# TensorE's rest of the program in both branches of a condition, and another order of the work ahead of the edge counts

**Profiler page.** The page is one execution under the profiler, slowest core; times in us unless marked ns, Lnnn a source line. Parts: engine busy times, 40 slices in busy tenths (PEclk is TensorE's granted clock), DMA queues, the critical chain, the costliest instruction groups (busy, mean ns, idle before and its releaser), DMA issues.

```text
span 1745.6 us, 32330 instructions
## 1 busy us (share of the span) xinstructions
PE 1713.4 (98%) x11894; PEld 1512.9 (87%) x11894; DVE 1205.9 (69%) x2215; ACT 802.0 (46%) x1322; POOL 555.1 (32%) x887
## 2 busy tenths in 40 slices
PE   7999999999999999999999999999999999999998
PEld 6998788888999888889998888899988888999877
DVE  7996359447776866477877573677766835777686
ACT  4667332136666231256663412466644123666531
POOL 1002513402333723023337340133354401233473
PEclk9999999999999999999999999999999999999999
DMA  4003410311111303121112122112130312111221
GB/s 134 1 1 123 141 43 37 138 43 64 46 46 31 118 31 104 63 64 47 46 31 97 55 89 79 46 45 60 34 99 27 102 54 73 38 46 61 69 91 71
DMA packets 64714, 113.07 MB, mean 65 GB/s; under 512 B 15254, under 2 KB 25622, under 8 KB 64576
## 3 DMA queue, kind: packets, MB, share of 16 engines
q1 hardware_dynamic: 64576, 111.22, 19.3%
HBM read 89.19 MB, written 22.00 MB: 64 GB/s over the span
## 4 chain that ended last, share of the span: by engine, by line
PE 90%; DVE 4%; issue 2%; DMA 1%; SPq 1%; POOL 1%; DVEq 1%; ACT 0%; ACTq 0%; POOLq 0%
PE ps L1545 58%; PE ps L1605 15%; PE ps L1700 7%; PE ps L1495 4%; PE ps L1530 2%; PE ps L1632 2%; PE ps L1646 2%; DVE masked_s L1267 1%; DMA rep<-rec_dram 1%; DVE hot L1095 1%; SPq L514 1%; DVE pT L1251 0%; DVE x_low L1116 0%; DVE hot L1098 0%; DVE w L1420 0%
## 5 line engine op out<-in xcount | busy, mean ns | idle before, releaser
L1251 DVE TENSOR_TENSOR pT<-ps,pT 128x640 fp32r<-128x640 f32 (+1 forms) x320 | 243.9, 804 | 162.3 <-ACT pT L1009 162.2
L1545 PE MATMUL ps<-yT,w 128*128 128x512 f32 (+1 forms) x1728 | 330.0, 352 | 0.0
L1545 PEld LDWEIGHTS ps<-yT,w 128*128 128x128 f32 x1728 | 280.6, 189 | 44.8
L1009 ACT CAST pT<-ps 128x640 fp32r<-128x640 f32 (+1 forms) x320 | 202.5, 685 | 254.4 <-PE ps L1700 248.6
L1545 PE MATMUL ps<-kh,q_parts 128*128 128x512 f32 (+3 forms) x1440 | 310.5, 360 | 6.7 <-DVE small L1267 6.7
L1545 PEld LDWEIGHTS ps<-kh,q_parts 128*128 128x128 f32 (+1 forms) x1440 | 243.0, 186 | 53.1 <-issue 5.9
L1545 PE MATMUL ps<-w,kh 128*128 128x512 f32 (+1 forms) x960 | 235.3, 396 | 4.1 <-POOL kh L744 4.0
L1605 PE MATMUL ps<-pT,v 128*128 128x256 f32 (+3 forms) x1600 | 215.6, 281 | 0.0
L1545 PEld LDWEIGHTS ps<-w,kh 128*128 128x128 f32 (+1 forms) x960 | 173.7, 186 | 43.8 <-DVE y L1398 4.7
L946 ACT ACTIVATE s<-masked_s,small 128x1250 f32 (+1 forms) x156 | 211.3, 1354 | 0.0
L1605 PEld LDWEIGHTS ps<-pT,v 128*128 128x128 f32 (+1 forms) x1600 | 200.2, 190 | 0.0
(11 more groups left out here) (192 smaller groups left out, 2530.9 us busy)
## 6 DMA issues: line engine op xcount, KB each, us to landing
mask<-mask_dram SPq DMA_DIRECT2D x24, 640.0 KB, 5.1
x_spill<-x SPq DMA_DIRECT2D x36, 256.0 KB
x<-x_spill SPq DMA_DIRECT2D x36, 256.0 KB, 7.1
rep<-rec_dram SPq DMA_DIRECT2D x64, 128.0 KB, 3.3
w_raw<-in_L_gnn_m_w_dram SPq DMA_DIRECT2D x8, 1024.0 KB, 5.8
mask_y<-mask_dram SPq DMA_DIRECT2D x12, 640.0 KB, 5.2
mask_dram<-mask_out SPq DMA_DIRECT2D x10, 640.0 KB, 2.9
x<-in_x_dram SPq DMA_DIRECT2D x2, 2304.0 KB
```

The lines of the kernel that those rows point to most:

```text
L1009: nc.scalar.copy(pT[:, 0, turned_places(gh, half), k * P:k * P + R], turn_bank(half, R)).then_inc(p_high, 1)
L1251: nc.vector.tensor_tensor(pT[:, 1, places, k * P:k * P + R], turn_bank(half, R), pT[:, 0, places, k * P:k * P + R].bitcast(F32), ALU.subtr ...
L1545: mine = mm(to, left(a), right(b), start=first and n == 0, stop=final and n == 2)
```

**Timings so far.**

| | us |
|---|---|
| time, median of 3 runs | 1746.96 (1745.22 to 1748.32) |
| the profiled execution | 1747.33 |
| its span | 1745.6 |
| TensorE (PE) busy | 1713.4 (98%) |
| VectorE (DVE) busy | 1205.9 (69%) |
| ScalarE (ACT) busy | 802.0 (46%) |
| GpSimd (POOL) busy | 555.1 (32%) |
| chain that ended last | PE 90%, DVE 4%, issue 2% |

**Task.**

```python
    def _L0_gnn_ref(feat, W1, b1, W2, b2, eps, src, dst):
        msgs = feat[src]
        neigh = jax.ops.segment_sum(msgs, dst, num_segments=feat.shape[0])
        rst = (1.0 + eps[0]) * feat + neigh
        h = jnp.maximum(rst @ W1 + b1, 0.0)
        h = h @ W2 + b2
        return h + feat
...
    edge_index = jnp.stack([src, dst])
    x = _layernorm(x + _L0_gnn_ref(x, L0_gnn_W1, L0_gnn_b1, L0_gnn_W2, L0_gnn_b2, L0_gnn_eps, src, dst), axis=-1)
    x = _layernorm(x + _L1_gnn_ref(x, edge_index, node_vec1, ...), axis=-1)
    return x
```

**Modification.** Ahead of the counts: `x` comes in five pieces of two tiles each, and TensorE and ScalarE wait for the pieces. VectorE's part up to the table is rewritten: its first casts no longer wait for GpSimd's constants, the four reductions are not chained one behind another, the copies `span` and `tl` are gone (the transposes and the comparisons read `spans` and PSUM directly), the copies of `edge` and `minus_dst` move to ScalarE, and the bounds take fewer steps. TensorE turns four tiles of `x` instead of two ahead of the product of the bounds. Some of GpSimd's clears move behind its part of the table. A destination tile has at least two quads instead of one. At the sums: TensorE runs the high parts of the first two products, then their low parts. The whole rest of TensorE's program becomes a function, called in each of the two branches.

```diff
@@ -409,7 +410,11 @@
         EXACT = 4096
         CONSTS = 12
         QUADS_AT, BEFORE_AT = 2 ** 8, 2 ** 14
-        TILES_DONE = 13
+        TILES_DONE = 9
+        LEAST_QUADS = 2
+
+        def x_piece(n):
+            return x_in_s[n], 32 if n == NG - 1 else 16
 
         FIRST_LOAD, LATER_LOADS = range(0, 4, 4), range(4, NT, 4)
 
...
@@ -442,7 +447,11 @@
                 sp.dma_start(x[:, 0:NT - 1, :], x_in[0:(NT - 1) * P].rearrange("(t p) d -> p t d", p=P)).then_inc(s_, 16)
                 sp.dma_start(x[0:rows(NT - 1), NT - 1, :], x_in[(NT - 1) * P:N]).then_inc(s_, 16)
 
-            load_x(x_in_s)
+            for n in range(NG):
+                whole = min(2, NT - 1 - 2 * n)
+                sp.dma_start(x[:, 2 * n:2 * n + whole, :],
+                             x_in[2 * n * P:(2 * n + whole) * P].rearrange("(t p) d -> p t d", p=P)).then_inc(x_in_s[n], 16)
+            sp.dma_start(x[0:rows(NT - 1), NT - 1, :], x_in[(NT - 1) * P:N]).then_inc(x_in_s[NG - 1], 16)
             sp.dma_start(eps1[:], eps0.rearrange("(o n) -> o n", o=1).broadcast_to([P, 1])).then_inc(eps_in, 16)
             sp.dma_start(l0_bias[:], b1.rearrange("(m p) -> p m", p=P), allow_slow_non_contiguous=True).then_inc(eps_in, 16)
             sp.dma_start(w1_l0[:], W1.rearrange("(k p) n -> p k n", p=P)).then_inc(w1_in, 16)
...
@@ -631,11 +640,6 @@
                 nc.gpsimd.iota(freq[32 * n:32 * n + 32, 0:1].bitcast(I32), [[0, 1]], base=1, channel_multiplier=1).then_inc(freq_ready, 1)
             pool.wait_ge(freq_ready, QUARTERS - 1)
             nc.gpsimd.memset(four_groups[:], 0.0).then_inc(groups_clear, 1)
-            nc.gpsimd.memset(mask_consts[:, 0:1], 1e-12).then_inc(mask_consts_set, 1)
-            nc.gpsimd.memset(mask_consts[:, 1:2], NOTHING).then_inc(mask_consts_set, 1)
-            nc.gpsimd.memset(f_first[:], 0.0).then_inc(cond_clear, 1)
-            nc.gpsimd.memset(f_second[:], 0.0).then_inc(cond_clear, 1)
-            nc.gpsimd.memset(emb[:, 0, :], 0.0).then_inc(cond_clear, 1)
 
             def rstd_of(t, n):
 
...
@@ -679,6 +676,16 @@
             nc.gpsimd.tensor_tensor(two_of_four[:, 0, :], two_of_four[:, 1, :], two_of_four[:, 0, :], ALU.add).then_inc(group_step, 1)
             pool.wait_ge(group_step, 5)
             nc.gpsimd.tensor_copy(group_table[:, 0:3], two_of_four[:, 0, :]).then_inc(group_step, 1)
+            nc.gpsimd.memset(mask_consts[:, 0:1], 1e-12).then_inc(mask_consts_set, 1)
+            nc.gpsimd.memset(mask_consts[:, 1:2], NOTHING).then_inc(mask_consts_set, 1)
+            nc.gpsimd.memset(f_first[:], 0.0).then_inc(cond_clear, 1)
+            nc.gpsimd.memset(f_second[:], 0.0).then_inc(cond_clear, 1)
+            nc.gpsimd.memset(emb[:, 0, :], 0.0).then_inc(cond_clear, 1)
+            nc.gpsimd.memset(film_raw[:], 0.0).then_inc(padded, 1)
+
+            pool.wait_ge(padded, 1)
+            nc.gpsimd.affine_select(out=film_raw[0:32, 0:D], in_=film_raw[0:32, 0:D], compare_op=ALU.not_equal, fill=1.0,
+                                    base=-17, pattern=[[0, D]], channel_multiplier=1).then_inc(padded, 1)
             for k in range(KD):
                 pool.wait_ge(w1_high_done, k + 1)
                 nc.gpsimd.tensor_tensor(w1_low[:, k, :], w1_l0[:, k, :], w1_high[:, k, :].bitcast(F32),
...
@@ -814,9 +821,16 @@
                 nc.scalar.copy(xT[:, :, t * P:t * P + R],
                                ps[:, l0.bank["XT", t, 0], :].rearrange("p (k r) -> p k r", r=P)[:, :, 0:R]).then_inc(act_out, 1)
 
+            act.wait_ge(consts, 4)
+            act.wait_ge(idx_t, 1)
+            for a in range(2):
+                nc.scalar.copy(edge[:, a, 0:NE], ps[0:ET, a, 0:NE]).then_inc(edges_ready, 1)
+            act.wait_ge(edges_ready, 2)
+            nc.scalar.activation(minus_dst[:], edge[:, 1, :], ACT.Copy, scale=-1.0).then_inc(minus_dst_ready, 1)
             for t in range(6):
                 turned_x(t)
-            act.wait_ge(x_in_s, 32)
+            for n in range(NG):
+                act.wait_ge(*x_piece(n))
             act.wait_ge(tiles_s, TILES_DONE)
             act.wait_ge(minus_dst_ready, 1)
 
@@ -1034,45 +1048,34 @@
                 ins.then_inc(dv, 1)
                 dve.wait_ge(dv, step[0])
 
-            dve.wait_ge(consts, CONSTS)
             dve.wait_ge(idx_in, 64)
             for a in range(2):
                 nc.vector.tensor_copy(idx_f[:, 2 * a, :], idx_rows[:, 2 * a, :]).then_inc(tiles_s, 1)
                 nc.vector.tensor_copy(idx_f[0:NE - P, 2 * a + 1, :], idx_rows[0:NE - P, 2 * a + 1, :]).then_inc(tiles_s, 1)
             dve.wait_ge(tiles_s, 4)
             for a, R in ((0, P), (1, NE - P)):
-                chain(nc.vector.tensor_reduce(spans[0:R, 2 * a:2 * a + 1], idx_f[0:R, 2 + a, :], AX.X, ALU.min))
-                chain(nc.vector.tensor_reduce(spans[0:R, 2 * a + 1:2 * a + 2], idx_f[0:R, 2 + a, :], AX.X, ALU.max))
-                for n in (2 * a, 2 * a + 1):
-                    nc.vector.tensor_copy(span[0:R, n, :], spans[0:R, n:n + 1].broadcast_to([R, NT])).then_inc(tiles_s, 1)
-            dve.wait_ge(idx_t, 1)
-            nc.vector.tensor_copy(edge[:, 0, 0:NE], ps[0:ET, 0, 0:NE]).then_inc(tiles_s, 1)
-            nc.vector.tensor_copy(edge[:, 1, 0:NE], ps[0:ET, 1, 0:NE]).then_inc(tiles_s, 1)
-            for a in range(2):
-                nc.vector.tensor_copy(tl[:, a, :], ps[0:NT, 2 + a, 0:NE]).then_inc(tiles_s, 1)
-            dve.wait_ge(tiles_s, 10)
-            nc.vector.tensor_scalar(minus_dst[:], edge[:, 1, :], -1.0, None, ALU.mult).then_inc(minus_dst_ready, 1)
+                nc.vector.tensor_reduce(spans[0:R, 2 * a:2 * a + 1], idx_f[0:R, 2 + a, :], AX.X, ALU.min).then_inc(tiles_s, 1)
+                nc.vector.tensor_reduce(spans[0:R, 2 * a + 1:2 * a + 2], idx_f[0:R, 2 + a, :], AX.X, ALU.max).then_inc(tiles_s, 1)
+            dve.wait_ge(consts, CONSTS)
             chain(nc.vector.tensor_copy(tl_iota[:], tl_i32[:]))
+            nc.vector.tensor_scalar(tl_beyond[:], tl_iota[:], 1.0, 1.0 / 1024.0, ALU.add, ALU.mult)
             chain(nc.vector.tensor_copy(edge_of[:], edge_of_i[:]))
-            dve.wait_ge(tiles_s, 12)
-
-            nc.vector.tensor_scalar(rel[:, 0, :], tl[:, 1, :], edge_of[:, 0:1], None, ALU.is_ge)
-            chain(nc.vector.tensor_scalar(rel[:, 1, :], tl[:, 0, :], edge_of[:, 1:2], None, ALU.is_lt))
-            chain(nc.vector.tensor_tensor(rel[:, 0], rel[:, 0], rel[:, 1], ALU.mult))
-
-            chain(nc.vector.scalar_tensor_tensor(rel[:, 2], rel[:, 0], -1024.0, tl_iota[:], ALU.mult, ALU.add))
-            chain(nc.vector.scalar_tensor_tensor(rel[:, 1], tl_iota[:], 1.0, rel[:, 0], ALU.add, ALU.mult))
-            first_tile, beyond, some = bounds[:, 0:1], bounds[:, 1:2], bounds[:, 2:3]
-            chain(nc.vector.tensor_reduce(beyond, rel[:, 1], AX.X, ALU.max))
-            chain(nc.vector.tensor_reduce(first_tile, rel[:, 2], AX.X, ALU.min))
-
-            chain(nc.vector.tensor_scalar(some, first_tile, 0.0, 1024.0, ALU.is_lt, ALU.mult))
-            chain(nc.vector.tensor_tensor(first_tile, first_tile, some, ALU.add))
-            chain(nc.vector.tensor_scalar(beyond, beyond, 1.0, None, ALU.max))
-            chain(nc.vector.scalar_tensor_tensor(first_tile, beyond, -1.0, first_tile, ALU.add, ALU.min))
+            dve.wait_ge(idx_t, 2)
+
+            chain(nc.vector.tensor_scalar(rel[:, 0, :], ps[0:NT, 3, 0:NE], edge_of[:, 0:1], 1024.0, ALU.is_ge, ALU.mult))
+            chain(nc.vector.scalar_tensor_tensor(rel[:, 1, :], ps[0:NT, 2, 0:NE], edge_of[:, 1:2], rel[:, 0, :], ALU.is_lt, ALU.mult))
+
+            first_tile, beyond, before_end = bounds[:, 0:1], bounds[:, 1:2], bounds[:, 2:3]
+            nc.vector.tensor_tensor(rel[:, 0, :], rel[:, 1, :], tl_beyond[:], ALU.mult)
+            chain(nc.vector.tensor_tensor(rel[:, 2, :], tl_iota[:], rel[:, 1, :], ALU.subtract))
+            nc.vector.tensor_reduce(beyond, rel[:, 0, :], AX.X, ALU.max)
+            chain(nc.vector.tensor_reduce(before_end, rel[:, 2, :], AX.X, ALU.min))
+            nc.vector.tensor_scalar(beyond, beyond, 1.0, 1.5, ALU.max, ALU.add)
+            chain(nc.vector.tensor_scalar(before_end, before_end, 1024.0, None, ALU.add))
+            chain(nc.vector.scalar_tensor_tensor(first_tile, beyond, -2.5, before_end, ALU.add, ALU.min))
 
             chain(nc.vector.tensor_tensor(beyond, beyond, first_tile, ALU.subtract))
-            chain(nc.vector.tensor_scalar(beyond, beyond, 0.25, 0.375, ALU.mult, ALU.add))
+            chain(nc.vector.tensor_scalar(beyond, beyond, (LEAST_QUADS - 1) * HOT + 2.5, 1.0 / HOT, ALU.max, ALU.mult))
             nc.vector.tensor_scalar(beyond, beyond, ROUND, ROUND, ALU.add, ALU.subtract).then_inc(bounds_ready, 1)
 
             dve.wait_ge(bounds_turned, 1)
...
@@ -1086,6 +1089,7 @@
             chain(nc.vector.tensor_scalar(eps1[:], eps1[:], 1.0, None, ALU.add))
 
             dve.wait_ge(tiles_s, TILES_DONE)
+            dve.wait_ge(edges_ready, 2)
             dve.sem_inc(hot_used, HOT)
 
             def hots(j, t, n):
```

(227 more changed lines are left out.)

147 lines of the change are left out of this document (added).

**Outcome.** Change in run time: -0.4%.

| | before | after |
|---|---|---|
| median, us | 1746.48 (1744.52 to 1748.32, 6 runs) | 1738.71 (1738.5 to 1740.42, 6 runs) |
| span of the profiled execution | 1745.6 | 1737.1 |
| PE busy | 1713.4 | 1711.1 |
| DVE busy | 1205.9 | 1206.2 |

The kernel is faster: the ratio of the runs is 0.996, 95% interval 0.9949 to 0.9971; the medians lie 7.8 us apart. The forecast time was 1739.2 us.

The account below looks back on a forecast made before the run. The prediction took TensorE (98% busy) to bound the kernel, with VectorE's one-hots keeping pace with the counts up to 132 us. Gains of 3.0 + 0.75 + 4.1 = 7.8 us gave 1739.2 us, range 1735.5 to 1743.0.

Parts of the forecast that it names:

- an earlier start of the counts: Ahead of the counts: one-hots start 2.65 us earlier, put at 3.0 us with less waiting between the engines.
- the order of the first two sums: At the sums: two high passes first hide TensorE's wait for the low parts of x, a gain of 0.75 us.
- the exit of the condition: Behind the sums: without the jump, TensorE's 2.4 us stop and 1.65 us clock loss go, a gain of 4.1 us.
- The start of the one-hots: On VectorE ahead of the counts: first one-hot at 16.4 us instead of 19.05, a gain of 2.65 us.
- the landing of the bias: In the DMA queue behind x: eps and bias land at about 14.1 us, followed by 2.3 us of registers.
- the start of the counts carries over almost one to one to their end: Up to 132 us: VectorE's one-hots keep pace with the counts, so an earlier start nearly all reaches their end.
- less waiting between the engines: At the counts: raises the gain from the earlier one-hots from 2.65 to 3.0 us.
- The way to the other side: x pieces land together near 12.6 us, table held by four x tiles, one more 4.1 us stop: 1751 us; slower 0.03.

**Why the prediction was right, and where its steps missed.**

The forecast was 1739.2 us, the kernel took 1738.7, 7.8 under before. The forecast was a sum of three gains: 3.0 us from an earlier start of the counts, 0.75 from the order of the first two sums, 4.1 at the exit of the condition. The traces give 2.86, 0.75 and 4.39, and 0.5 us more behind that which was not placed. **The main cause is the exit of the condition: about 4.2 of the 7.8 us, measured alone.** That the first gain came out near its size is in part luck, as two errors in it cancel.

**The exit of the condition (forecast 4.1 us, right in cause and size).** Before, TensorE stopped for 2.6 us between its last sum and the first product of `H` (the sums times `W1`), with all data ready, and then ran at 0.59 of full clock over 4.0 us. With the rest of its program placed in both branches of the kernel before, and nothing else changed, the kernel took 1741.9 us against 1746.0. With the rest left behind both branches, but the branch that is jumped over cut from twelve products of sums to one, the stop was gone too (1742.4 us). So the jump as such costs next to nothing, and the jump over 240 matmuls costs the stop. That the stop is a fetch of code is the best reading and not fully shown: one packet of code moved in the first 1.3 us of it in the trace of before, and none at that place in the other two, but what filled the rest of the stop is not seen, and the length of the jump was not told from the place in the code where it lands. The Trainium skill, page "Advanced Engine Details and Errata", section "ISA Cache", has cache lines of 16 KB, 256 instructions each, for the code of an engine; the traces agree on the size, with 88 packets for 1.44 MB of code, 16.4 KB each. The same page, section "Control Flow Timing", gives about 51 ns for a branch that is always taken; the run with the short branch shows no hole that speaks against it.

The stop was worth more than its length. Of the 4.39 us in the traces, 2.75 are the earlier start of `H` (6.36 less the 3.61 gained until the third sum; the forecast took 2.4 for the stop) and the other 1.64 the clock (forecast 1.65): from the start of `H` to the product behind its first 84 matmuls it was 21.31 us before and 19.67 after. The Trainium skill, page "TensorE: Matmul & The Clock Gate", section "Part 1: The HAM clock gate", has two levels of the clock, 1.2 and 2.4 GHz, chosen by how busy the engine has been; this trace agrees: PEclk was 1.00 before the stop, fell to 0.50 just behind it, from 182.90 to 186.30 us, and is 1.00 there once the stop is gone.

**High parts first in the first two sums (forecast 0.75 us, right).** The two products took 10.10 us before (132.71 to 142.81) and 9.35 after (129.85 to 139.20): while VectorE makes the low parts of x, TensorE now has a second product's high parts to do. This was read from the traces; no run has it alone.

**The start of the counts (forecast 3.0 us, measured 2.86, but by terms that were each off).** Three things differ from the argument.
- The start of the one-hots was forecast at 16.4 us and came at 15.39. The step was right that VectorE, with a shorter chain, has its table near 12 us and then waits for the bias that stands in the queue behind x, and then 2.3 us for its registers. The mis-sized term is the landing of the bias: 12.9 us and not 14.1. In two other executions of nearly the same kernel it was 13.2 and 13.5.
- The step that the start of the counts carries over almost one to one to their end missed. The one-hots started 3.66 us earlier and ended 2.86 earlier. TensorE, now ahead of VectorE, stood idle for 2.29 us before its first count and 1.93 us after the first quad, and then ran at half clock from about 22 to 25 us; VectorE, whose buffers TensorE has to free, waited for it (1.5 us in all, against 0.5 in the run told next). With transposes put into both gaps the clock stayed at 1.00 and the stretch of the one-hots took 111.80 us instead of 113.42. So the half clock took back 1.6 us of the stretch. In the time of the whole kernel this is not clear of the noise.
- A gain that was left as "less waiting between the engines", and put at 0.35 us, came out at 0.8: in the three variants in which the clock did not fall there the stretch took 111.8 us, against 112.62 before. Before, TensorE waited 0.59 us for ScalarE's one-hots in its second quad, and ScalarE is free earlier now; that this is the reason was read from the trace and not tested. Put together, 3.66 + 0.82 - 1.62 = 2.86.

The pieces of x are what lets the shorter chain count, given the four tiles of x that are now turned ahead of the product of the bounds. With x in two transfers and all the rest of the change kept, VectorE had its bounds at 10.3 us, as early as with the pieces, but TensorE stood 4.77 us for x, with the four tiles ahead of the product of the bounds, and the one-hots started at 19.10, as before (19.05). That kernel took 1741.1 us, 4.9 under its before where the whole change is 7.8 under. The way to the other side that the prediction named (the pieces of x land together near 12.6 us, and the doubled program brings one more stop) did not come about: TensorE turned its first tile at 7.32 us, not at 12.66, and no second stop was seen.

**What to carry to other kernels.**

The exit of a condition in a long unrolled program can cost far more than a branch: here the jump over 240 matmuls cost 4.2 us, part of it as half clock behind the stop. If the engine is the bound, put what follows into both branches, or keep the other branch short; the first took 4.2 us off here, the second 3.6. When a bounding engine is made ready earlier than the one that feeds it, look at the granted clock behind the new gaps, since idle times of 2 to 3 us were followed by some 3 us at half clock. When a chain is shortened, look at what its consumer has queued ahead of it: 5 us less on VectorE were worth 3.7 us at the start of the one-hots with x in pieces, and nothing with x in two transfers and four of its tiles ahead of the bounds.

**What the runs showed of the hardware that was not expected.**

- Two idle times of TensorE of 2.29 and 1.93 us, with 2.4 us of counts between them, were followed by half clock (PEclk 0.50), as was a single one of 3.11 us. Idle times of 0.88 and 1.51 us in the same place were not.
- Ahead of that, PEclk and the pace disagree: the profile prints 1.00 for 0 to 16 us, but the first 16 transposes of x took 3.67 us and the 24 from 11.15 us on took 2.81. The idle time of 4.77 us with x in two transfers fell into such a part, with 16 transposes behind it in 3.65 us, and so says nothing on what brings the clock down.
- Moving two small loads (0.5 and 4 KB) ahead of x in the one DMA queue delayed the first tile of x at TensorE from 7.32 us (or earlier: there it did not wait for x) to 8.80, although x was issued only 0.88 us later.
- The doubled program of TensorE moved no more code: 88 packets, 1.44 MB, before and after.
